# Router logits of the second layer from raw rows inside attention's last steps, and weight splits placed elsewhere around the first gathers

**Trace summary.** The page is one execution under the profiler, slowest core; times in us unless marked ns, Lnnn a source line. Parts: engine busy times, 40 slices in busy tenths (PEclk is TensorE's granted clock), DMA queues, the critical chain, the costliest instruction groups (busy, mean ns, idle before and its releaser), DMA issues. The chain is left out here.

```text
span 835.3 us, 15880 instructions
## 1 busy us (share of the span) xinstructions
PE 766.1 (92%) x6126; PEld 670.3 (80%) x6126; DVE 443.1 (53%) x848; ACT 366.2 (44%) x611; POOL 310.9 (37%) x363
## 2 busy tenths in 40 slices
PE   5789999999999987898998998886899999999997
PEld 3469999999999965565665664645799999999997
DVE  7766345544634225777677674259446345444530
ACT  3215445534534301456546556231246345544631
POOL 3154554463434252232132122102734544464133
PEclk9999999999999997799999999897999999999999
DMA  9424543354242144012222110070542652454122
GB/s 330 127 71 135 155 130 86 101 149 121 51 121 26 15 113 152 36 47 79 78 80 105 57 51 3 26 228 3 185 110 64 159 127 62 129 138 108 38 25 25
DMA packets 60070, 80.27 MB, mean 96 GB/s; under 512 B 11140, under 2 KB 46980, under 8 KB 59988
## 3 DMA queue, kind: packets, MB, share of 16 engines
q1 hardware_dynamic: 44660, 60.35, 21.6%
q0 software_dynamic: 15360, 19.23, 12.6%
HBM read 51.72 MB, written 19.01 MB: 85 GB/s over the span
## 5 line engine op out<-in xcount | busy, mean ns | idle before, releaser
L610 DVE SCALAR_TENSOR_TENSOR second_h_lo<-second_ps_h,second_h_hi 128x320 fp32r<-128x320 f32 x128 | 62.9, 492 | 104.5 <-ACT second_h_hi L469 104.5
L610 DVE SCALAR_TENSOR_TENSOR first_h_lo<-first_ps_h,first_h_hi 128x320 fp32r<-128x320 f32 x128 | 62.9, 492 | 104.5 <-ACT first_h_hi L469 104.5
L386 POOL DMA_INDIRECT after_first<-first_scaled,first_add_now x40 | 69.6, 1740 | 115.2 <-ACT first_scaled L462 112.0
L386 POOL DMA_INDIRECT out_dram<-second_scaled,second_add_now x40 | 69.2, 1729 | 115.5 <-ACT second_scaled L462 112.9
L1104 DVE TENSOR_REDUCE at_maxima<-at_ps_front 128x4 f32<-128x512 f32 (+2 forms) x96 | 96.8, 1039 | 20.9 <-PE at_ps_front L1232 20.7
L986 POOL TENSOR_SCALAR_AFFINE_SELECT at_probs<-at_probs 128x512 f32<-128x512 f32 x64 | 39.9, 635 | 142.4 <-ACT at_probs L1044 142.4
L721 PE MATMUL second_ps_o<-second_w_hi,second_h_hi 128*128 128x256 f32 x320 | 91.2, 285 | 0.0
L721 PE MATMUL first_ps_o<-first_w_hi,first_h_hi 128*128 128x256 f32 x320 | 91.1, 285 | 0.0
L721 PE MATMUL second_ps_o<-second_w_lo,second_h_hi 128*128 128x256 f32 x320 | 90.0, 281 | 0.0
L721 PE MATMUL second_ps_o<-second_w_hi,second_h_lo 128*128 128x256 f32 x320 | 90.0, 281 | 0.0
L721 PE MATMUL first_ps_o<-first_w_hi,first_h_lo 128*128 128x256 f32 x320 | 89.9, 281 | 0.0
(11 more groups left out here) (271 smaller groups left out, 1751.8 us busy)
## 6 DMA issues: line engine op xcount, KB each, us to landing
first_w_raw<-in_L_ffn_w_dram SPq DMA_DIRECT2D x16, 1024.0 KB, 8.7
second_w_raw<-in_L_ffn_w_dram SPq DMA_DIRECT2D x16, 1024.0 KB, 6.6
at_q_stack<-at_pre_hi SPq DMA_DIRECT2D x16, 256.0 KB, 2.5
at_k_stack<-at_pre_hi SPq DMA_DIRECT2D x16, 256.0 KB, 2.5
x<-_attn_hidden_states_dram SPq DMA_DIRECT2D x4, 512.0 KB, 6.0
normed_rows<-first_xn SPq DMA_DIRECT2D x4, 512.0 KB, 7.0
x<-after_first SPq DMA_DIRECT2D x4, 512.0 KB, 6.1
at_q_stack<-at_pre_lo SPq DMA_DIRECT2D x8, 256.0 KB, 2.8
```

What stands on the lines that cost most here:

```text
L386: pool.indirect_dma_start(sum_rows, bass.IndirectOffsetOnAxis(ap=add_now[par][:, s:s + 1], axis=0), scaled[par][:, s, :], None, bounds_che ...
L610: v.scalar_tensor_tensor(h_lo[:, f, a * HALF:(a + 1) * HALF], ps_h[:, f % 2, a, 0:HALF], 0.0, h_hi[:, f, a * HALF:(a + 1) * HALF].bitcast( ...
```

**Old kernel.**

- runs: 839.9, 833.71, 839.33 us; median 839.33
- the profiled execution: 837.06 us, span 835.3 us, mean granted clock of TensorE 0.966
- TensorE busy: 766.1 us (92%)
- VectorE, ScalarE, GpSimd busy: 443.1 (53%), 366.2 (44%), 310.9 us (37%)
- DMA: 80.27 MB, mean 96 GB/s

**Reference program.**

```python
x = x + 0.5 * ffn(layernorm(x), Wg, w1, w2)
x = x + attention(layernorm(x), w_qkv, w_o)      # 16 heads of 16, causal
x = x + 0.5 * ffn(layernorm(x), Wg, w1, w2)

# ffn: mixture of 8 experts, top 2, capacity C = ceil(1.25 * 2048 * 2 / 8) = 640
probs = softmax(xr @ Wg)                          # 2048 x 8
gate_vals, expert_idx = top_k(probs, 2)
pos = place of each (token, choice) in its expert's queue; kept = pos < C
h = relu(dispatched @ w1[e]); out = h @ w2[e]     # 640x256 @ 256x1024 @ 1024x256
result[token] += gate * out
```

**Change tried.**

- **Gate first, norm later.** `softmax` and the order of logits within a row don't change if all logits of it are shifted. The gate weight is centred (its column mean over the 256 inputs is taken off, by a product with `mean_of`), so `x @ gate` on raw rows is the logit times the row's standard deviation. Top 2 is found on these; only the exponent's input is multiplied by the inverse deviation, on GpSimd.
- **First head.** TensorE turns raw `x` as soon as it is loaded and three small tables are there. Three batches go through the wide product as before, the last as 8 small products with tokens as the stationary side, straight into rows. Spins of 16, 12 and 6 replace 10 and 10; their operand is now all ones.
- **Norm.** Power, Newton step and offset of all 16 tiles run once on GpSimd; the 16 normalised tiles are written by ScalarE (`ACT.Identity` with scale and bias).
- **Second head.** In attention's plan, `turn_x` (8 transposes of raw `x`, one 128x1024 copy on ScalarE) and `logits` (8 small products, one 128x32 copy on VectorE) for batches 0 to 2 stand in steps 14 and 15, those of batch 3 at the end; `("project", 2)` moves to the end of step 14. Logits and moments live in tiles that outlast the blocks.
- **Weights.** w1 of the second block's expert 0 is loaded at attention's start and split in step 14, into tiles that also serve as the third pair of stacks. w2's difference moves behind the first `xt_lo`.
- **Routing.** No bf16 copy; `start` and `column` stand before the wait for the places; `of_tile` is 32 small operations that multiply by the token number at once, and GpSimd's part is gone. VectorE writes both `gather_now` itself.
- **DMAs of the first block.** The gate weight follows the first chunk of rows, w1 and w2 have semaphores of their own, the attention weights come early, and the copy of `x` to HBM is written from SBUF.

The diff, cut to the steps that the prediction speaks of:

```diff
+        chain(pool.tensor_tensor(inverse, variance, self.minus_half[:], ALU.pow))
...
+            act.activation(self.xn[:, t, :], self.x[:, t, :], ACT.Identity, bias=self.offset[:, t:t + 1],
+                           scale=self.inverse[:, t:t + 1]).then_inc(normed, 1)
...
+                sp.dma_start(w1_raw[:], w1[0].rearrange("(k p) f -> p k f", p=P)).then_inc(w1_loaded, 16)
+            sp.dma_start(w2_raw[:], w2[0].rearrange("(f p) c -> p f c", p=P)).then_inc(w2_loaded, 16)
+            if first_phase:
+                aw.load(sp, w_qkv, w_o)
...
+            norm.inverses(pool, Chain(pool, pool_chained), first_phase)
+            pool.wait_ge(norm.has_offset, 1)
+            pool.wait_ge(below_ready, 1)
+            pool.tensor_tensor(exp_in[:], below[:], norm.inverse[:].unsqueeze(2).broadcast_to([P, T, E]),
+                               ALU.mult).then_inc(exp_asked, 1)
...
-            gather(0, 0)
-            gather(1, 1)
+            for e in range(2):
+                pool.wait_ge(rows_listed, e + 1)
+                pool.sem_inc(staged, 1)
+                fetch(e)
...
+                rows(0, 2)
+                exponentials()
+                rows(2, BATCH)
+                act.wait_ge(w2_loaded, 16)
+                split_w2(0, 0)
+            else:
+                exponentials()
+                rows(0, BATCH)
...
-            chain(v.tensor_copy(taken_bf[:], taken[:]))
...
+                v.tensor_scalar(of_tile[:, n, :], slots[:], column[:, n:n + 1], token[:, n:n + 1], ALU.is_equal, ALU.mult)
                 v.tensor_scalar(of_lane[:, n, :], const.lane[:], in_tile[:, n:n + 1], None, ALU.is_equal).then_inc(lane_ready, 1)
...
-            if not first_phase:
-                split_w1(0, 0)
-            split_w2(0, 0)
...
+            split_x(0, 0, 0)
+            split_w2(0, 0)
+            split_x(0, 0, 1)
+            split_x(0, 0, 2)
...
+            pe.wait_ge(const.turn_ready, 3)
+            if first_phase:
+                spin(pe, const, ps_x[:, 1, :], 16)
+                for g in range(BATCH):
+                    pe.wait_ge(x_loaded[g], 16)
...
+                    if g == 0:
+                        spin(pe, const, ps_x[:, 1, :], 12)
+                    if g == 1:
+                        pe.wait_ge(wg_loaded, 16)
+                        for k in range(DK):
+                            last = pe.matmul(ps_x[:, 0, 0:E], const.mean_of[:], wg[:, k, :], start=(k == 0), stop=(k == DK - 1))
+                        last.then_inc(gate_mean, 1)
+                        spin(pe, const, ps_x[:, 1, :], 6)
+                        pe.wait_ge(gate_centred, 1)
+                    if g > 0:
+                        last = wide_logits(g - 1)
...
+        if v == UNITS - 2:
+            return (N[0] + [("turn_x", 0)] + N[1] + turns + N[2] + [("logits", 0)] + N[3] + outputs + [("weights",)] + N[4] +
+                    [("turn_x", 1)] + N[5] + [("project", BATCH - 2)])
+        if v == UNITS - 1:
+            return N[0] + [("logits", 1)] + N[1] + N[2] + [("turn_x", 2)] + N[3] + outputs + N[4] + [("logits", 2)] + N[5]
...
+             ("turns", None, (last, 1)), ("project", last), ("turn_x", last), ("logits", last)]
...
+                act.activation(first_w.hi[:], w1_raw, ACT.Copy).then_inc(w1_hi_done, 1)
...
+                v_.tensor_tensor(first_w.lo[:], w1_raw, first_w.hi[:].bitcast(F32), ALU.subtract)
...
+                for t in range(QT):
+                    for k in range(DK):
+                        last = pe.matmul(banks[:, 0, t * E:(t + 1) * E], x_t[:, k, t * P:(t + 1) * P], const.gate[:, k, :],
+                                         start=(k == 0), stop=(k == DK - 1))
```

389 lines of the change are left out of this document (217 added, 172 removed).

**Estimate beforehand.** Six stretches around the TensorE-bound expert loops were taken as what is left to gain. Terms -6.85 - 0.1 - 2.0 - 11.85 + 2.0 - 2.75 = -21.55 took 837.06 to 815.5, median 816.5 us, range 808 to 824.

**Effect.** The edit saved 1.3% of the run time.

Four runs of each: 825.67 us median now (823.37 to 828.0) against 836.63 before (833.71 to 839.9); the ratio is 0.9868, 95% interval [0.9843, 0.9893]. The change gains 1.3%, where 2.7% was forecast, and 825.67 lies above the range of 808 to 824. The direction was right, and half of the gain is missing.

The account below looks back on a forecast made before the run.

Parts of the forecast that it names:

- The second head's mechanism: Last addition to second search: addition, transposes, copy, products, copy in a row; attention's end 1.3 us later, net gain 11.85 us.
- The first head: Start to first top-2 search: TensorE's own work is the chain, search at 21.3 instead of 28.15, gain 6.85 us.
- The first gather issue: Slot list to GpSimd's first gather issue: 1.1 us instead of 1.44, since VectorE writes the first indices itself.
- I count nothing (bounds -1 to +1.2): Routing: 32 small of_tile operations, at most 6.4 us, counted at zero because TensorE's spins set a pace of their own.
- list to expert, -2.0 and -2.75 forecast: Slot list to first expert: 11.2 us against 13.13 and 13.90, gains of 2.0 and 2.75 us.
- The fifth's rows are turned 2.67 later: List to expert: rows of the fifth gather issue are transposed 2.67 us after that issue ends.
- And the expert starts 1.46 after that: List to expert: the first expert starts 1.46 us after the fifth issue's rows are turned.
- rival 2: List to expert: w2 split stretches the fifth gather issue by up to 2.2 us, twice; 821 to 823; 0.25 with rival 3.
- 2.5 us for the power: Second routing: GpSimd's power, taken as 2.2 us, stops VectorE's two-input operations; with exponent scaling 2.5 us lost, bounds 0 and 6.
- The 0.20 for the dropped cast: Routing: one VectorE cast goes, counted as 0.20 us of the 0.5 us saved there.
- Rival 4: Expert loops: TensorE's granted clock falls; 30 us of work at half clock would give 846.5 us, slower than before; chance 0.02.
- Rival 3: Second gather waits for stores of late-normalised rows; shares' store 4 us late gives 819.5 us; 0.25 together with rival 2.

Follow-up runs that it names:

- e7: Changed kernel with the logits of batches 0 to 2 moved from attention's last two steps to behind the last addition; 838.41 us.
- e8: Changed kernel plus two probes in the second block: a 128x768 GpSimd product beside the search, 32 small VectorE operations in idle time; one run, 826.54 us.
- e1: Changed kernel with the routing's one-hot tiles as before: four batched VectorE tests and four GpSimd products; 815.21 us.
- e4: Changed kernel with tile tests batched on VectorE, no GpSimd product, and the token number multiplied in with of_lane; 815.26 us.
- e2: Changed kernel with w2's difference behind the third xt_lo and TensorE's wait for it only ahead of the output products; 820.10 us.
- e3: Changed kernel with 36 instead of 60 TensorE spins behind the list; 819.84 us.
- e6: Changed kernel with 24 instead of 40 spins ahead of the second block's rank products; 825.28 us.
- e10: Changed kernel with 16 more TensorE spins behind the third group of transposes, in its idle 2.23 us; 823.89 us.
- e5: Changed kernel with the edits of e4, e2 and e6 together, and 44 instead of 60 spins behind the list; 813.38 us.

**Why the prediction was wrong, and where it was right.**

**Right.** What bounds the kernel, that is the six stretches around the loops. The second head's mechanism: transposes, copy, products and copy stand in the order given, and 13.15 was forecast from the addition to the search, 13.06 measured. That both of its numbers were met so closely (the last addition came 1.23 later, 1.3 forecast) is partly luck. The two steps themselves became 2.18 longer in this pair of traces (33.87 to 36.05, e7), and the way from the first expert up to them, which the change hardly touches, came out 0.95 shorter. In the variants with the same code the steps take up to 37.7 us and addition to search 6.5 to 8.1; from the last score maximum to the search it is 43.0 to 45.8 us against 53.86 before, a gain of 8.0 to 10.9 where the forecast had 11.85. The shorter ones ran between the last two additions at a granted clock of 1.00, the longer ones at 0.92. The first head was better by 1.63, a size and not a mechanism: the start 0.26 earlier, four groups of transposes at 0.96 from start to start instead of 1.09, the small products 1.81 from their start to the next step instead of 2.2, the gate's mean and the last steps 0.2 less each. The first gather issue: 1.1 forecast, 1.10 and 1.05 measured; the issues 1.25 apart.

**Wrong: "I count nothing (bounds -1 to +1.2)" for the small `of_tile` operations.** They cost 2.65 us in each block (9.34 to 11.99), outside both bounds. The price was worked out as at most what `of_lane` does, 0.20 each, 6.4 in all. It is what they take (0.20), by luck: the two `of_lane` in 0.40 of the earlier trace rows start 0.16 apart and last 0.24 each, and the second pointer of `of_tile` makes up the difference (e8). The step that failed is the next one, to set these 6.4 against spins of TensorE that "set a pace of their own" and not against what they replace on VectorE: four operations at 0.40, 1.6 us, and the hold of one `of_lane` a part under GpSimd's product, 0.55 (0.79 instead of 0.24, e1), 2.2 in four parts. That is 6.4 - 1.6 - 2.2 = 2.6, and even without the hold the rows gave a VectorE that was busy for 17.35 of 18.92 us, to which 6.4 - 1.6 = 4.8 would be added. VectorE is the bound of this stage, and TensorE's spins only fill its gaps: with the same spins, e1 and e4 bring it back to 9.35 and 9.12.

**Wrong: list to expert, -2.0 and -2.75 forecast, +0.90 and -0.80 measured.** Two of its four terms failed. "The fifth's rows are turned 2.67 later": 4.05 and 3.32, since the spins overran. Their number was not changed, but the earlier trace rows had 8 of them in 1.88, and with slower pairs the clock had not come back at the list. "And the expert starts 1.46 after that": 2.61, since the w2 difference had slid from its due time, 6.1 after the first issue, to 8.7 (569.79 to 578.48), in front of the last two `xt_lo`. The text had seen the danger of that difference only for the first five gather issues (rival 2), which it did not touch: the eighth was stretched to 2.87 here, the ninth to 2.33 in the first block, and the first expert doesn't wait for them. The section of the Trainium skill that rival 2 names for the reason speaks of operations of VectorE in its two-port modes; that a subtraction with two inputs does it too is shown by the traces, where the issue ends 0.82 behind it (581.58 and 580.76), and not by that section. e2 and e3 show the two terms apart.

**Wrong: 2.5 us for the power.** It lasted 3.05 us (2.2 taken, bounds 1.0 and 4.1), and the effect was the wrong one. "While it runs, VectorE's two-input operations stand still" does not hold for a power, and does for a product (e8). The rule of the Trainium skill, SBUF — State Buffer, Who interferes with whom, that the shared ports are locked for the whole instruction, agrees with the trace for products (1.20 us for one of 0.29) and for the reduction, which it exempts; for the power the measurement decides, and there it does not agree. The second routing was 3.50 longer all the same: 2.65 by `of_tile`, 0.9 by 40 spins ahead of the ranks that ran slower than full clock (6.97 us, e6), two costs that the sum had at nothing and that came to more than the one it had. The 0.20 for the dropped cast did not come either (`taken`, above).

**Not in the sum: the loops.** They were counted at nothing since no line in them changed. The wait of 2.23 us ahead of the first product costs 1.0 to 1.5 us in the loop behind it (e2, e10). Against the kernel before the loops grew by only 0.29 and 0.58, since that kernel's took 239.2 at a granted clock of 1.00, for a reason that stays open. Rival 4 had the place right but not the size: 18 us at 0.91 are some three at half clock (an estimate), not 30.

Rival 3 did not come true: the first gather waited for no store, and was issued 1.05 after the list.

**What to carry to other kernels.**

When a batched operation is cut into small ones, set the small ones' time against the whole of what goes, and ask first which engine the stage's busy time names as its bound; an engine that is 92% busy there pays for every added operation. A filler that is a fixed number of spins is a delay as soon as the clock is lower than where it was tuned, and long work that stands in an in-order queue by its due time needs its due time worked out again when something before it slides. Put work that only a later product needs behind all work that the first product waits for, wait included.

**What was not expected of the hardware.**

- GpSimd's power of 16 columns takes 2.90 to 3.05 us (128x4 took 1.017) and holds VectorE not at all; a product of 768 columns takes 1.46 us and holds a two-input operation to its end.
- A VectorE operation of 40 columns and one of 128 cost 0.15 and 0.16 us; a second pointer operand with its multiplication adds 0.05 to 0.07.
- TensorE's granted clock was 1.00 over the first 18 us of the second loop in e2 (1.02 us of waiting ahead of it) and e10 (0.49), 0.91 in the changed kernel (2.23), but also 0.91 in e5 (1.02, after gaps of 0.6 to 0.9). In e1 the first loop had 1.00 behind a wait of 1.76 and the second 0.91 behind 1.02, so the length of the wait alone doesn't decide between 1 and 2 us; what does stays open.
- A VectorE subtraction with both inputs in SBUF (the w2 difference) stretches an issue of an indirect DMA on GpSimd from 0.95 to 2.87 us when the issue starts under it; it ends 0.82 behind the subtraction.
- Attention's length, 244.6 to 248.7 us with the same code, was not traced to a cause (1.6 of it come in the last two steps, where the clock differs); nor was why both loops of the kernel before take 239.2 us at a granted clock of 1.00, when 238.2 is had here.
